# Blocks of experts spread evenly over two lanes, and a third of the gate and up weights made bf16 in DRAM beforehand

## The diff under test

The empty blocks are spread among the filled ones: of the 48 steps of a lane, a step's block is the filled one that stands at the same share of the lane, and where two steps fall on the same filled block one of them is empty and keeps the expert of its neighbour. The four parts of an expert's weights (three of gate and up, one of down) get tensors of their own. The third part of gate and up is cast into a staging buffer by the DMA and written back to DRAM as bf16 during units 8 to 29, in 64 pieces, and the expert loads read that copy. The staging buffers take the place of the sixth slot of projection weights. The first expert's first part is loaded at unit 24, its other parts in the last unit, and three parts of the second lane's first expert right after that unit's projections.

```diff
+PARTS = (GUC, GUC, GUC, NIC * D)
+PIECE = GUC // 2
+NPC = GUC // PIECE
...
+    w2_scr = dram("w2_scr", [NE * 128, GUC], BF16, "Internal")
...
-    wsl = [vw(i * 16384, [128, NDCH, PW], BF16) for i in range(6)]
+    wsl = [vw(i * 16384, [128, NDCH, PW], BF16) for i in range(5)]
+    stage = [vw(81920 + i * 8192, [128, PIECE], BF16) for i in range(2)]
...
+    PU = [u for u in range(NTG, NU - 2) if u % NTG not in (NTG - 1, 2) or u > 3 * NTG]
+    UPTO = [sum(NE * NPC * (i + 1) // len(PU) - NE * NPC * i // len(PU) for i, v in enumerate(PU) if v <= u) for u in range(NU)]
...
+            for n in range(UPTO[u - 2], UPTO[min(u, NU) - 1]):
+                e, i = n // NPC, n % NPC
+                sp.wait_ge(bl[n % 2], 16 * (n // 2 + 1))
+                sp.dma_start(out=w2_scr[e * 128:(e + 1) * 128, i * PIECE:(i + 1) * PIECE], in_=stage[n % 2]).then_inc(bs[n % 2], 16)
...
+        def piece(n):
+
+            e, i = n // NPC, n % NPC
+            if n >= 2:
+                pool.wait_ge(bs[n % 2], 16 * (n // 2))
+            pool.dma_start(out=stage[n % 2], in_=w_d[2][e * 128:(e + 1) * 128, i * PIECE:(i + 1) * PIECE]).then_inc(bl[n % 2], 16)
...
+        def part(i, b):
+
+            pool.indirect_dma_start(
+                out=wpart[b % 2][i], out_offset=None, in_=(w_d[0], w_d[1], w2_scr, w_d[3])[i],
+                in_offset=bass.IndirectOffsetOnAxis(ap=ldidx[:, b:b + 1], axis=0),
+                bounds_check=last_row, oob_is_err=False,
+            ).then_inc(ld[b % 2] if i == 3 else lg[i][b % 2], 16)
...
+            if u == 3 * NTG:
+
+                pool.wait_ge(p_mm, W_END[11])
+                part(0, 0)
...
+            for n in range(UPTO[u - 1], UPTO[u]):
+                piece(n)
+
+        pool.wait_ge(p_mm, G0[NU - 1] + 4)
+        part(1, 0)
+        pool.wait_ge(p_mm, G0[NU - 1] + 12)
+        for i in range(2):
+            pool.wait_ge(bs[i], 16 * (NE * NPC // 2))
+        part(2, 0)
+        part(3, 0)
+        pool.wait_ge(p_mm, G0[NU])
+        for i in range(3):
+            part(i, 1)
         attention_ended(pool)
...
             if b + 2 < NB:
-                pool.wait_ge(p_gu, 3 * b + 2)
-                part(0, b + 2, la)
-                pool.wait_ge(p_gu, 3 * b + 3)
-                part(1, b + 2, lb)
+                for i in range(3):
+                    pool.wait_ge(p_gu, 3 * b + i + 1)
+                    part(i, b + 2)
             if b:
                 stored(b - 1)
                 if b + 1 < NB:
                     pool.wait_ge(p_dn, 4 * b)
-                    part(2, b + 1, ld)
+                    part(3, b + 1)
...
             for c in range(3):
                 if b:
                     pe.wait_ge(d_h, 3 * (b - 1) + c + 1)
+                pe.wait_ge(lg[c][b % 2], 16 * (b // 2 + 1))
...
+                step(dve.tensor_sub(r_nL, used, r_hf))
+                step(dve.tensor_sub(r_nL, r_nL, r_hf))
+                step(dve.tensor_scalar(r_k1, r_hf, float(NB // 2), None, op0=ALU.mult))
+                step(dve.tensor_scalar(r_gs, cidx[:, CI_S:CI_S + NB], r_nL, r_k1, op0=ALU.mult, op1=ALU.add))
+                step(dve.tensor_tensor(r_gs, r_gs, cidx[:, CI_L:CI_L + NB], op=ALU.mult))
+                step(dve.scalar_tensor_tensor(r_lim, cidx[:, CI_S:CI_S + NB], r_hf, r_gs, op0=ALU.mult, op1=ALU.add))
...
-                step(dve.tensor_tensor(r_C, r_gs.unsqueeze(2).to_broadcast([128, NB, NE]),
-                                       r_inc.unsqueeze(1).to_broadcast([128, NB, NE]), op=ALU.is_ge))
+                step(dve.tensor_scalar(r_inc, r_inc, float(NB // 2), None, op0=ALU.mult))
+                step(dve.tensor_tensor(r_C, r_lim.unsqueeze(2).to_broadcast([128, NB, NE]),
+                                       r_inc.unsqueeze(1).to_broadcast([128, NB, NE]), op=ALU.is_gt))
```

More of the change, by code:

```diff
@@ L44 @@
 SLOT = 3 * GUC + NIC * D
-PART = SLOT // 3
+PARTS = (GUC, GUC, GUC, NIC * D)
+PIECE = GUC // 2
+NPC = GUC // PIECE
 FAR = 1000000.0
@@ L126 @@
 RT_N = RT_Q + 4
-RT_ALL = 62
+RT_ALL = 61
 def build_program():
@@ L141, in build_program @@
     rwt_d = dram("rwt", [128, NDCH * NE], F32, "ExternalInput")
-    wall_d = dram("wall", [NE * 128 * 3, PART], F32, "ExternalInput")
+    w_d = [dram(f"w{i}", [NE * 128, n], F32, "ExternalInput") for i, n in enumerate(PARTS)]
     flag_d = dram("flag", [128, 1], F32, "ExternalInput")
@@ L177, in build_program @@
     tok_sb = sb("tok_sb", [128, NB, 2], I32)
-    ldidx = sb("ldidx", [128, 3, NB], I32)
+    ldidx = sb("ldidx", [128, NB], I32)
     none_i = sb("none_i", [128, NB * 2], I32)
@@ L246, in build_program @@
     r_g, r_up = (vw(RO + 27520 + 256 * i, [128, NPAIR], F32) for i in range(2))
+    r_st = vw(RO + 3072, [128, NPAIR], F32)
     r_hf, r_nL, r_k1 = (vw(RO + 28032 + 64 * i, [128, 1], F32) for i in range(3))
     r_gs, r_lim, r_eb, r_eq, r_row = (vw(RO + 28288 + 384 * i, [128, NB], F32) for i in range(5))
-    wslot = vw(0, [128, 2 * SLOT], BF16)
+    wpart = [[vw(o, [128, n], BF16) for o, n in zip(offs, PARTS)]
+             for offs in ((16384, 32768, 73728, 49152), (0, 90112, 106496, 122880))]
     _e = 4 * SLOT
@@ L261, in build_program @@
     XT1 = bank6_bf
-    wos = [vw(i * 16384, [128, 4, D], BF16) for i in range(4)]
-    yk = [vw(65536 + i * 32768, [128, TOPK, D], F32) for i in range(2)]
-    o_in = [vw(131072 + i * 16384, [128, NH, PW], BF16) for i in range(2)]
+    wos = [vw(16384 + i * 16384, [128, 4, D], BF16) for i in range(4)]
+    yk = [vw(81920 + i * 32768, [128, TOPK, D], F32) for i in range(2)]
+    o_in = [vw(o, [128, NH, PW], BF16) for o in (147456, 0)]
     xc = [vw(163840 + i * 8192, [128, D], F32) for i in range(3)]
@@ L277, in build_program @@
     xs = [sem("xs0"), sem("xs1")]
-    wl = [sem(f"wl{i}") for i in range(6)]
+    wl = [sem(f"wl{i}") for i in range(5)]
+    bl = [sem("bl0"), sem("bl1")]
+    bs = [sem("bs0"), sem("bs1")]
     xl = [sem("xl0"), sem("xl1")]
@@ L290, in build_program @@
     tk_z, tk_s, tk_l = sem("tk_z"), sem("tk_s"), sem("tk_l")
-    la, lb, ld = ([sem(f"{n}{i}") for i in range(2)] for n in ("la", "lb", "ld"))
+    lg, ld = [[sem(f"lg{c}{i}") for i in range(2)] for c in range(3)], [sem("ld0"), sem("ld1")]
     xgl = [sem(f"xgl{i}") for i in range(3)]
@@ L396, in weight @@
         def weight(i):
-            if i >= 6:
-                pool.wait_ge(p_mm, W_END[i - 6])
-            pool.dma_start(out=flat(wsl[i % 6]), in_=wqkvg_d[i, :, :]).then_inc(wl[i % 6], 16)
+            if i >= 5:
+                pool.wait_ge(p_mm, W_END[i - 5])
+            pool.dma_start(out=flat(wsl[i % 5]), in_=wqkvg_d[i, :, :]).then_inc(wl[i % 5], 16)
+        def piece(n):
[3 more added lines that the diff above has]
+            pool.dma_start(out=stage[n % 2], in_=w_d[2][e * 128:(e + 1) * 128, i * PIECE:(i + 1) * PIECE]).then_inc(bl[n % 2], 16)
         pool.dma_start(out=mask_bf[:], in_=mask_d).then_inc(l_mask, 16)
@@ L422, in pool_program @@
             pool.wait_ge(xs[i], 16 * (NM // 2))
[L423 to L433, removed]
-            pool.wait_ge(p_mm, G0[u])
-            for j in range(4 * (u - NTG - 2), min(4 * (u - NTG - 1), NPAIR)):
+        weight(4)
+        weight(5)
+        weight(6)
+        last_row = pool.to_reg(NE * 128 - 1)
+        def part(i, b):
[4 more added lines that the diff above has]
+            ).then_inc(ld[b % 2] if i == 3 else lg[i][b % 2], 16)
+        for u in range(NTG, NU - 1):
+            q = u // NTG
+            pool.wait_ge(p_mm, G0[u])
+            if u == NTG + 2:
+                pool.wait_ge(d_pos, 1)
+                pool.wait_ge(l_tk, 16)
+                pool.wait_ge(tk_z, 16)
+                pool.wait_ge(d_rt, RT_ALL)
+                pool.wait_ge(p_tot, 1)
+                weight(7)
+                weight(8)
+            if u % NTG == NTG - 1:
+                for i in range(4 * q + 5, 4 * q + 8):
+                    weight(i)
+            if u == 2 * NTG:
+                weight(12)
+            if u == 3 * NTG:
+                pool.wait_ge(p_mm, W_END[11])
+                part(0, 0)
+            if u == NU - 2:
+                pool.wait_ge(tk_s, 16 * NPAIR)
+                pool.dma_start(out=tok_sb[:], in_=tok_scr.rearrange("(p b) two -> p b two", p=128)).then_inc(tk_l, 16)
+            for j in range(max(4 * (u - NTG - 2), 0), min(max(4 * (u - NTG - 1), 0), NPAIR)):
                 pool.indirect_dma_start(
@@ L487, in pool_program @@
         rows(0)
-        part(0, 0, la)
-        part(1, 0, lb)
         rows(1)
[L491 to L494, removed]
+        part(3, 1)
         rows(2)
@@ L507, in pool_program @@
                     pool.wait_ge(p_dn, 4 * b)
-                    part(2, b + 1, ld)
+                    part(3, b + 1)
         pool.wait_ge(p_gu, 3 * (NB - 1))
-        for i in range(3):
+        for i in range(2):
             pool.dma_start(out=flat(wos[i]), in_=wo_d[i, :, :]).then_inc(wol[i], 16)
+        pool.wait_ge(p_dn, 4 * (NB - 1))
+        pool.dma_start(out=flat(wos[2]), in_=wo_d[2, :, :]).then_inc(wol[2], 16)
```

(39 more changed lines are left out.)

## The computation

```python
xn = _layernorm(x, axis=-1)                  # x: 4 x 4096 x 2048, f32
x = x + attn(xn, Wq, Wk, Wv, Wg, Wo) + ffn(xn, router_w, gate_w, up_w, down_w)

# attn: 16 heads of 128; g = log_sigmoid(xn @ Wg) / 16
state = state * exp(g_t)[..., None] + k_t[..., None] * v_t[..., None, :]
o_t = einsum('bhk,bhkv->bhv', q_t, state)    # then o @ Wo

# ffn: 32 experts, 768 wide, the best 4 of a token
probs = softmax(x @ router_w.T); rw, sel = top_k(probs, 4); rw = rw / rw.sum()
for each expert e:
    h = silu(x @ gate_w[e].T) * (x @ up_w[e].T)
    acc += (rw where sel == e)[:, None] * (h @ down_w[e].T)
```

## Where the time went without the edit

| | |
|---|---|
| time, median of 3 | 5076.33 us (4797.79 to 5120.2) |
| time of the profiled execution | 4785.72 us |
| its span on the slowest core | 4784.0 us (cores: 4664.8 to 4784.0) |
| TensorE busy (matmuls) | 3732.3 us, 78% |
| VectorE / ScalarE / GpSimd busy | 28% / 21% / 12% |
| HBM read / written | 2123.24 MB / 153.26 MB |
| chain that ended last | TensorE 59%, DMA 23% |

### One profiled run, no edit

One profiled execution on the slowest core, in us unless ns is written; L12 is line 12 of the kernel. 1 busy time (PEld: TensorE's weight loads), 2 busy tenths in 40 slices (PEclk: granted clock), 3 DMA queues, 4 the chain that ended last, 5 costly groups with the idle time before them and its releaser, 6 DMA issues.

```text
span 4784.0 us, 55480 instructions; the slowest of 8 cores (4664.8 to 4784.0 us)
## 1 busy us (share of the span) xinstructions
PE 3732.3 (78%) x19780; PEld 1778.0 (37%) x19780; DVE 1320.5 (28%) x2264; ACT 983.1 (21%) x1795; POOL 555.9 (12%) x579
## 2 busy tenths in 40 slices
PE   5889989999999994665866776657656867996676
PEld 2445444444444442322332333223222323442232
DVE  3555553333333331111111111111101111221455
ACT  2444323333333331111111111101101111111000
POOL 0000000000000001111211211112111212231000
PEclk9999999999999996887987888878778978998788
DMA  8233631151131105699999979999988989004897
GB/s 207 106 131 108 155 75 54 49 111 54 40 80 58 36 28 105 136 173 179 192 199 193 175 162 181 192 190 192 190 174 165 198 165 199 27 1 87 271 330 296
DMA packets 96729, 677.71 MB, mean 142 GB/s; under 512 B 45584, under 2 KB 46128, under 8 KB 58448
## 3 DMA queue, kind: packets, MB, share of 16 engines
q0 software_dynamic: 74576, 445.32, 49.1%
q1 hardware_dynamic: 19584, 161.73, 10.0%
q10 hardware_dynamic: 2304, 67.11, 3.9%
HBM read 2123.24 MB, written 153.26 MB: 476 GB/s over the span
## 4 chain that ended last, share of the span: by engine, by line
PE 59%; DMA 23%; another core or an unknown queue 10%; DVE 4%; issue 2%; ACT 1%; DVEq 0%; SPq 0%; POOL 0%; ACTq 0%; POOLq 0%
PE bank L555 30%; PE bank L660 17%; DMA arena<-wall,ldidx 16%; PE bank L683 8%; DMA out<-arena 4%; DMA arena<-xm 1%; DMA arena<-wo 1%; DMA arena<-xp 1%; DVE arena L1118 1%; PE bank L706 1%; DVE stat L860 1%; DVE arena L911 1%; PE bank_t L644 1%; PE bank L527 1%
## 5 line engine op out<-in xcount | busy, mean ns | idle before, releaser
L555 PE MATMUL bank<-arena 128*128 128x512 bf16 x7168 | 1607.9, 381 | 21.6 <-DVE arena L890 14.3
L660 PE MATMUL bank<-arena 128*128 128x512 bf16 x4608 | 1119.5, 406 | 539.1 <-DMA arena<-wall,ldidx 539.1
L555 PEld LDWEIGHTS bank<-arena 128*128 128x128 bf16 x7168 | 692.9, 98 | 814.0 <-issue 43.3
L660 PEld LDWEIGHTS bank<-arena 128*128 128x128 bf16 x4608 | 468.6, 103 | 1150.1 <-issue 696.2
L683 PE MATMUL bank<-arena 128*128 128x512 bf16 x2304 | 561.6, 404 | 192.6 <-DMA arena<-wall,ldidx 189.5
L1091 DVE TENSOR_TENSOR arena<-arena,bank 128x256 bf16<-128x256 f32 x288 | 121.4, 422 | 1538.9 <-ACT arena L837 1538.9
L837 ACT ACTIVATE arena<-bank 128x256 f32<-128x256 f32 x288 | 110.3, 383 | 1646.7 <-PE bank L660 1643.7
L458 POOL DMA_INDIRECT arena<-wall,ldidx x288 | 286.9, 996 | 1176.6 <-PE bank L660 1101.0
L683 PEld LDWEIGHTS bank<-arena 128*128 128x128 bf16 x2304 | 232.3, 103 | 483.4 <-issue 262.0
L706 PE MATMUL bank<-arena 128*128 128x512 bf16 x1024 | 243.0, 401 | 150.8 <-DVE arena L1114 72.2
L1101 DVE COPY arena<-bank 128x512 f32<-128x512 f32 x192 | 132.8, 692 | 612.7 <-PE bank L683 612.7
(11 more groups left out here) (121 smaller groups left out, 2034.8 us busy)
## 6 DMA issues: line engine op xcount, KB each, us to landing
arena<-y_scr ACTq DMA_DIRECT2D x16, 4096.0 KB, 18.2
arena<-xn_scr SPq DMA_DIRECT2D x24, 2048.0 KB, 10.1
arena<-wqkvg POOLq DMA_DIRECT2D x16, 2048.0 KB, 25.6
arena<-xm SPq DMA_DIRECT2D x32, 1024.0 KB, 6.8
xn_scr<-arena SPq DMA_DIRECT2D x9, 2048.0 KB, 8.1
arena<-xp SPq DMA_DIRECT2D x16, 1024.0 KB, 7.3
out<-arena SPq DMA_DIRECT2D x16, 1024.0 KB, 16.8
xtok_scr<-arena SPq DMA_DIRECT2D x16, 512.0 KB, 3.5
```

The lines of the kernel that those rows point to most:

```text
L555: mm = pe.matmul(P[g % 3][:], l, r, start=(c == 0), stop=(c == NDCH - 1))
L660: mm = pe.matmul(GU[c][:], xT[b % 2][:, dch, :], w[:, o:o + 512], start=(dch == 0), stop=(dch == NDCH - 1))
```

## Measured

Change in run time: -7.1%.

The kernel after takes 4447 to 4477 us, with a median of 4449 us; the ratio to the kernel before is 0.929, with a 95% interval of 0.924 to 0.934. So the change is worth about 340 us.

A forecast was written before the change was run, and what follows sets the result against it. The DMA was taken to bound most of the experts' stage. Spread, bf16 third and early loads together gave 460 to 510 us, counted as 430, with 10 us against: 4,360 us from 4,786, range 4,180 to 4,560.

The forecast's parts named there:

- the bf16 copy: Experts' stage: the bf16 third, 67 of 302 MB of loads, at half cost saves 150 to 200 us of DMA time.
- the size of the spread: Experts' stage: roughly 250 us of load-free empty blocks, put between loads, cover waiting; uneven experts keep some waits.
- The early loads: Last unit before the experts' stage: loading the first expert there saves some 60 us.
- The pieces in the units: Units: 200 MB more traffic, where DMA share is 0.20 and TensorE is never idle, costs 10 us.
- The way to the other side: Weight waits stay 729 us (one load behind one block), pieces hold units' loads back 100 us: 4,880 us; slower 0.05.

## Review

### Why the prediction was right in its direction and its gain 90 us too large

The forecast was 4,360 us, against 4,786 of the profiled execution before; the median is 4,449. The direction held and the range of 4,180 to 4,560 contains it. The forecast gain of 430 us was 340.

**The main cause** of the gain is the bf16 copy: for most of its length the stage of the experts is bound by what the DMA has to read, and over a fifth of the weights (67 of 302 MB) is now read as bf16. With that copy alone taken out the kernel took about 4,635 us, so 185 of the 340 us hang on it, and the DMA's working time in the stage, 2,064 us without and 1,889 with the copy, falls by as much as the stage does (2,373 to 2,197 us on core 7). The prediction had put 150 to 200 us on this term, taking half the cost for a load without a cast and giving as its ground a plain 2 MB load that landed in 10.1 us where a casting one took 25.6. The size came out right. The two rows alone do not show it: these loads also go through different queues and at different moments.

A second comparison bears the half out. From 2200 to 2400 us, with its DMA saturated, the kernel before moved 192 GB/s, and there a kernel with evenly spaced loads, which reads the copy, moved 212, counted where the data land. In the stage 403 MB land or are stored: 32 loads of 9.44 MB are 302 of weights, 8,192 rows of 4 KB are 34, and 8,192 results of 8 KB are 67. Of them 302 MB are cast from twice as many bytes in the former kernel, and 235 in the latter. So DRAM moved 192 x (2 x 302 + 101) / 403 = 336 GB/s and 212 x (2 x 235 + 168) / 403 = 336 GB/s, both estimates from the traces by the stage's mix: the same rate at DRAM under two rates at the landing. The two come out so equal by the choice of the window; the other saturated windows of these kernels moved 184 to 196 and 204 to 220 GB/s, or 322 to 343 and 323 to 348 by the same estimate. The Trainium skill, in "HBM Reference", section "Specifications (TRN2)", gives about 358 GB/s for a core while the other core of its pair streams too. The estimate of 336 lies 6% under it, and no run here has a core alone.

**The step that failed** is the size of the spread: "Spreading puts the roughly 250 us of load-free empty blocks between loads, where they cover waiting". The prediction took the whole length of the empty blocks as gain and then 30 to 80 us off because "uneven experts keep some waits", which leaves 170 to 220. Alone, the spread brought 90 us (4,696 after 4,786), and taking it out of the whole change cost 87. That is 80 to 130 us less, as much as the whole forecast missed. The empty blocks do come between loads, but the DMA's idle time, 457 us of the stage on the slowest core before, was 390 with the spread alone: the pause was mostly strewn about and not used. A lane's weights can be loaded only once its slot is used up, with one block of the other lane to hide behind, and the spread places the empty blocks evenly among the blocks and not among the changes of expert.

What the spacing of the changes is worth was measured with constant experts in place of the routed ones: with the same 32 loads and 96 blocks the kernel took 4,221 us when the two lanes change three blocks apart and about 4,540 when they change together. On core 7 TensorE waits 427 us for weights in the kernel after and 209 with the even spacing. So with constant experts 250 us and more were there to be had: with the empty blocks last, routed experts and the rest of the change in place, the kernel took 4,536. The prediction also left out that the time is that of the slowest core. The spread alone shortened the cores' spans by 20 to 200 us, and by 200 and 195 on cores 4 and 6; but core 3, the slowest before and after, gained 86, and core 7, then the next to it, 20. That each core's own order of changes sets this is likely from the runs with constant experts, and was not counted core by core.

**A cost that was put at nothing** is the spread's longer routing arithmetic on VectorE. Over the eight cores the attention ends at 1,834 to 1,842 us before, and at 1,831 to 1,842 with the pieces but without the spread; it ends at 1,847 to 1,863 with the spread alone, which has no pieces, and at 1,846 to 1,861 in the kernel after. So the spread costs some 15 us there, which its 87 to 90 us already contain. TensorE's waits at the projections for VectorE show a part of it: 22 to 25 us on every core with the spread, 13 to 15 without it.

**The early loads** had 60 us in the prediction, without a reading to show it. Without them the kernel took 4,478 to 4,496 us, so they bring 30 to 45. They remove 51 us of waiting for the first weights, and the gather of the first rows then stands behind them, as one wait of 36 us.

**The pieces in the units** had 10 us against them and cost less. The DMA share in the units went from 0.20 to 0.83 and TensorE stayed at 698.7 busy of 700 us, and the ends of the attention above do not come later with them.

**The way to the other side** (4,880 us: waits stay at 729 us and the pieces hold back the units) did not come. Its reason was half right: what sets the waits is indeed a load behind one block and not the total alone, as the two even schedules show with equal bytes and waits of 209 and 490 us. But fewer bytes per load shorten the waits too: on core 7 they are 541 us without the copy and 427 with it.

Together: 185 for the copy, 87 for the spread and about 40 for the early loads, each measured by taking it out of the whole, are 312 of the 340 us. The rest, some 28 us, was not assigned; the parts' own semaphores, which came with the four tensors, were in all three of these kernels and were not taken out alone.

### What to carry to other kernels

Where a stage is bound by casting loads, count the bytes on the source's side: making a narrow copy in DRAM during an earlier stage with an idle DMA paid back one for one here (about 175 us of DMA work, 176 us of the stage), and it cost the TensorE-bound stage nothing that could be seen. Before giving compute the task of hiding loads, ask of each load what runs between the moment its buffer comes free and its use: idle compute spread by an even count of blocks was worth 20 to 200 us by core and 90 us in the kernel's time, and parting two loads that meet was worth 320 us between two constant schedules. Where cores have different data, size such a change on every core, for the slowest one afterwards can be another. Test an even schedule with constants in place of data-dependent ones; it tells in one run what the unevenness costs.

### What was not expected of the hardware

TensorE's granted clock rose, and its busy time fell, along with its waits. With the same 9,034 or 9,035 matmuls in the stage on core 7, TensorE was busy for 1,768 us at a granted clock of 0.85 where it waited 684 us for weights (before), 1,730 at 0.89 with 427 us of such waits (after), and 1,698 at 0.94 with 209 (evenly spaced, changes apart). So the waits that went were worth somewhat more than their own length: 70 us of busy time went with 474 us of them.

In the profiled execution of the kernel after, TensorE paused between transposes that wait for no semaphore, up to 2.8 us at a time and 67 to 74 us in all, on cores 2 and 3 only. No other core, and no other profile, has more than 5 us of such pauses at any line. What it waits for stays open.
